# Moving the loads of h in the second product from SyncE's queue to ScalarE's, one ring place less ahead

## The chip, the cores and the metric

One core of one Trainium2 chip runs the whole program. The metric is the device time of one execution in microseconds. Three executions of the kernel before gave 1439.85, 1440.55 and 1441.56 us; their median is 1440.55 us. One more execution was profiled.

## The reference, cut to what matters

Two layers act on x (32 batches of 64 tokens, 512 values each, in float32), each added to its input:

```python
x = x + _L0_xattn_ref(_layernorm(x), ctx, Wq, Wk, Wv, Wo)   # attention, 32 heads
x = x + _L0_ffn_ref(_layernorm(x), c1_w, c2_w, w1, w2t)

# _L0_ffn_ref, for 2048 tokens xf of 512 values, INTER = 1792, SPARSITY = 32
inter = xf @ c1_w.T @ c2_w.T                     # scores, 1792 a token
idx = argmax over each block of 32 + jnp.arange(0, INTER, 32)
h = relu(einsum(w1[idx], xf))
out = einsum(h, w2t[idx])
```

The expression `argmax + arange` is kept as it stands: it picks a row for each of 56 blocks of a token. The kernel does the feed-forward layer densely. It forms h for all 1792 rows (the first product, xf by w1), makes a mask of the chosen rows from the scores, multiplies h by it and forms the second product, masked h by w2.

## The kernel before, in words

**Layout.** The 2048 tokens are 4 tiles T of 512. The 1792 rows of w1 and w2 are 14 chunks of 128 (NI = 14). The program has a part for projections, a part for attention, and at the end the feed-forward part, which works on a pair of token tiles at a time. `p` is the pair: 0 or 1. Each pass p has 7 jobs of the first product, which leave h in DRAM (`h_d`), and then 28 slots of the second product (14 chunks for each of the pair's two tiles). `number` counts the slots of both passes, 28p + slot; a slot's tile is T = number // 14 and its chunk is i = number % 14.

**Every product is three passes.** float32 operands are split into a high part (rounded) and a low part (the rest), and TensorE adds up high by high, high by low and low by high (lines 74, 75, 76). So ScalarE writes high parts by a copy, and VectorE or GpSimd writes low parts by a subtraction.

**A slot of the second product**, for a number n:
- a DMA brings h(n) from DRAM into one of four places of a ring, `hid` (`load_h`, line 1097, DMA on line 1103). It waits until the place's last user, `low_used(n - 4)`, is through, and until the job that wrote that h has landed in DRAM.
- `masks` (line 1363, matmuls on line 1376) spreads the chosen rows over the chunk, for two numbers at once; the wait for the transposed scores `chosenT` of a tile stands in the masks of its first chunk, number 0 or 14 of a pass.
- `use` (line 1282, VectorE, line 1286) multiplies h by the mask, `high_used` (line 1222, ScalarE, line 1226) writes its high part, `low_used` (line 1288, VectorE, line 1291) its low part.
- `down` (line 1380, TensorE) does 12 matmuls of 512 columns, three passes for each of 4 groups of 128 tokens, with w2's rows of the chunk.

VectorE and ScalarE work two numbers ahead: in slot s they do use(s + 2), high_used(s + 2) and low_used(s + 2), with numbers counted inside the pass. The masks of the numbers s + 3 and s + 4 stand at the end of each odd slot s, so the masks of 14 and 15 stand at the end of slot 11.

**Beside this, in the slots of the first tile**, the scores of the pair's second tile are still made: `choose` on VectorE (line 1268) writes the chosen rows as bfloat16 (line 1279), four pieces to a chunk of 128 tokens, and `transpose_chosen` (line 1106, DMA on line 1113) transposes a chunk by DMA into `chosenT`. The four transposes of the second tile stand in slots 0, 2, 6 and 9 (CHUNK_SLOT). ScalarE makes the high parts of w2's rows (`high_w2_row`, line 1196), one row a slot. In pass 0, from slot 10 on, the slots also hold the norm, the transposes and the sums of the next pair's tokens.

**The queues.** Each engine has its program written out by hand, and runs it in order. SyncE (SP) issues nearly all DMAs. In a slot its order is: a transpose if it is the turn, `load_w2` of the row six ahead (line 1126), `load_h` of number + 6, the weights of the next first product in slot 18 of pass 0, `load_res` (line 1132), `load_x` (line 1080), and after slots 13 and 27 the four stores of the output (line 1136). A wait in one of these holds all behind it. ScalarE issues only four loads of `wv` at the very start (line 516) and four stores of x1 (line 821). Its order in a slot: pieces of the next pair (pass 0, slots 17 to 21), high_used(s + 2), high_w2_row, more pieces, a root or two halves of the norm (`normalize_act`, line 1209).

Of the kernel before, what the change touches and what calls it, by code (L numbers as in the profile page):

```python
# [20 lines left out]
NI = INTER // P  # L21
# [911 lines left out]
class FeedForward(Products):  # L933
# [160 lines left out]
        sp.dma_start(self.h_d[2 * e + tile, self.weights_of(job)], self.qo[:, job % 2, tile]  # L1094
                     ).then_inc(self.q_stored[job % 2], 16)

    def load_h(self, sp, number):
        T, i = number // NI, number % NI
        job = self.job_of(number)
        wait(sp, self.used_low, number - self.H_RING + 1)  # L1100
        sp.wait_ge(self.q_stored[job % 2], 32 * (job // 2 + 1))
        half = slice(i // (NI // 2) * TT, (i // (NI // 2) + 1) * TT)
        sp.dma_start(self.hid[:, number % self.H_RING], self.h_d[T, i % (NI // 2), :, half]
                     ).then_inc(self.h_loaded[number % self.H_RING], 16)

    def transpose_chosen(self, sp, chunk):
# [292 lines left out]
def layer(nc, shared, x, ctxT, w_pairs, wv, wo, c1, c2, w1_pairs, w2, q_d, k_d, v_d, x1_d, h_d, out):  # L1399
    with ExitStack() as stack:  # L1400
# [72 lines left out]
        @block.sync  # L1473
        def _(sp):
            for i in range(4):
                pr.load_context(sp, 0, i)
            for i in range(4, 8):
                pr.load_context(sp, 0, i)
            for job in range(2):
                pr.load_w(sp, job)  # L1480
            for tile in range(2):
                pr.load_x(sp, tile)
            for e in GROUP_LIST:
                for v in range(pr.UNITS):
                    pr.store_v(sp, e, v)
                    if v == 1 and e > 0:
                        for tile in range(2):
                            pr.store_job(sp, pr.FIRST_JOB[e] - 1, tile)
                for job in range(pr.FIRST_JOB[e], pr.FIRST_JOB[e] + pr.JOBS[e]):
                    pr.load_w(sp, job + 2)  # L1490
                    if e == 0:
                        for i in (*pieces_of(job)[0], *pieces_of(job)[1]):
                            pr.load_context(sp, 1, i)
                    if e == 2 and job - pr.FIRST_JOB[2] in (0, 1):
                        pr.load_x(sp, 2 + job - pr.FIRST_JOB[2])
                    if job == CONSTANTS - 2:
                        ff.load_c1(sp)
                        ff.load_c2(sp)
                    if job == JOBS - 1:
                        at.load_k(sp, 1)  # L1500
                        at.load_wo(sp, 2)
                        at.load_v(sp, 1)
                    if pending(job) is not None:
                        for tile in range(2):
                            pr.store_job(sp, job - 1, tile)
                    part = job - MIXED + 9
                    if part in range(4):
                        at.load_q(sp, 0, part)
                    if part == 4:
                        at.load_k(sp, 0)  # L1510
                    if part == 5:
                        at.load_v(sp, 0)
                    if job == JOBS - 3:
                        for number in range(2):
                            at.load_wo(sp, number)
                    if job == JOBS - 2:
                        for pair in range(HG // 2):
                            at.load_q(sp, 1, pair)
            for tile in range(2):
                pr.store_job(sp, JOBS - 1, tile)  # L1520
            for k in range(TB, SLOTS + TB):
                u, j = k // TB, k % TB
                at.load_wo(sp, k - TB + at.WO_AHEAD + 1)
                for tile in range(2):
                    for r in range(TC):
                        if k == ROW_LOADS[tile][r]:
                            ff.load_x(sp, tile, r)
                if k in (SLOTS - 1, SLOTS):
                    ff.load_first_w(sp, k - SLOTS + 1)
                if j in range(HG // 2):  # L1530
                    at.load_q(sp, u + 1, j)
                if j == HG // 2:
                    at.load_k(sp, u + 1)
                    at.load_v(sp, u + 1)
                if u % GROUPS == 2 and j == 6 and u < at.STEPS:
                    at.load_x(sp, u // GROUPS)
            for p in range(2):
                for job in range(ff.FIRST_JOB[p], ff.FIRST_JOB[p] + ff.JOBS[p]):
                    i = ff.weights_of(job)
                    if i + 2 < ff.JOBS[p]:  # L1540
                        ff.load_w(sp, job + 2)
                    if i > 0:
                        for tile in range(2):
                            ff.store_job(sp, job - 1, tile)
                    if i in CHUNK_JOB:
                        ff.transpose_chosen(sp, 2 * TC * p + CHUNK_JOB.index(i))
                    if i == 3:
                        for row in range(3):
                            ff.load_w2(sp, NI * p + row)
                    if i == ff.JOBS[p] - 2:  # L1550
                        for number in range(ff.H_RING):
                            ff.load_h(sp, 2 * NI * p + number)
                    if i == ff.JOBS[p] - 1:
                        for row in range(3, 5):
                            ff.load_w2(sp, NI * p + row)
                        for tile in range(2):
                            ff.store_job(sp, job, tile)
                        ff.load_w2(sp, NI * p + 5)
                        for number in range(ff.H_RING, ff.H_RING + 2):
                            ff.load_h(sp, 2 * NI * p + number)  # L1560
                for slot in range(2 * NI):
                    number, T, i = 2 * NI * p + slot, 2 * p + slot // NI, slot % NI
                    if slot in CHUNK_SLOT:
                        ff.transpose_chosen(sp, 2 * TC * p + TC + CHUNK_SLOT.index(slot))
                    if slot + 6 < NI:
                        ff.load_w2(sp, NI * p + slot + 6)
                    if slot + ff.H_RING + 2 < 2 * NI:
                        ff.load_h(sp, number + ff.H_RING + 2)
                    if p == 0 and slot == LOAD_W_SLOT:
                        for job in range(ff.FIRST_JOB[1], ff.FIRST_JOB[1] + 2):  # L1570
                            ff.load_first_w(sp, job)
                    if i in range(3, 3 + TC):
                        ff.load_res(sp, T, i - 3)
                    if p == 0 and slot in range(TC):
                        ff.load_x(sp, 2, slot)
                    if p == 0 and slot - 7 in range(TC):
                        ff.load_x(sp, 3, slot - 7)
                    if i == NI - 1:
                        for c in range(TC):
                            ff.store_y(sp, T, c)  # L1580
            sp.wait_ge(ff.y_stored, 16 * TC * NT)
# [43 lines left out]
        def _(act):  # L1625
# [103 lines left out]
            for p in range(2):  # L1729
# [19 lines left out]
                for slot in range(2 * NI):  # L1749
                    number = 2 * NI * p + slot  # L1750
                    pieces = PIECE_SLOT.get(slot, ()) if p == 0 else ()
                    for piece in pieces[:1]:
                        ff.copy_xT(act, 1, piece)
                        ff.high_plain(act, 1, piece)
                    if slot + 2 < 2 * NI:
                        ff.high_used(act, number + 2)
                    if slot + 3 < NI:
                        ff.high_w2_row(act, NI * p + slot + 3)
                    for piece in pieces[1:]:
                        ff.copy_xT(act, 1, piece)  # L1760
                        ff.high_plain(act, 1, piece)
                    if p == 0:
                        if slot in ROOT_SLOT:
                            ff.root(act, ROOT_SLOT[slot])
                        for tile, r in NORM_SLOT.get(slot, ()):
                            ff.normalize_act(act, tile, r)
                        if slot in T_SLOT:
                            ff.copy_t(act, 2 + T_SLOT.index(slot))
                        if slot in SPLIT_SLOT:
                            ff.high_sums(act, 1, SPLIT_SLOT.index(slot))  # L1770
                        if slot == HIGH_W_SLOT:
                            ff.high_next_w(act)
# [356 lines left out]
```

## Time and profile before

| what | value |
|---|---|
| median of three runs | 1440.55 us |
| the profiled execution, its own time | 1440.71 us |
| its span | 1439.0 us |
| TensorE's granted clock in it | 1.00 (2.4 GHz) |
| busy share: PE, DVE, ACT, POOL | 99%, 63%, 55%, 34% |
| first second product (28 slots of pass 0) | about 1182 to 1277 us |
| second second product (28 slots of pass 1) | about 1352 to 1436 us |

PE is TensorE, DVE is VectorE, ACT is ScalarE, POOL is GpSimd, SP is SyncE; SPq and ACTq are the sequencers of SyncE and ScalarE as they issue DMAs. The span is measured from the first to the last recorded work; the execution's own time is 1.7 us longer. In the rows of the trace, the first number is the start in us from the span's start, the second the duration in us.

### The profile page before, as it was taken

Reading aid. Unit: us, or ns where it says so; the run is one execution under the profiler, and the core shown is the slowest. Engines: PE = TensorE matmul, PEld = TensorE weight load, DVE = VectorE, ACT = ScalarE, POOL = GpSimd, SP = SyncE. Lnnn points to the kernel's source line nnn. Section 1 sums busy time; section 2 is a strip of 40 time slices with the busy share of each in tenths; the row PEclk is TensorE's granted clock in tenths of the full one; section 3 lists DMA queues with packets and bytes.
Section 4 is the critical chain, followed back from the end, with each engine's and each line's share of the span. In section 5 each row is a group of like instructions: output and inputs, shape, how many; then the busy total and the mean of one; then the engine's idle time right before and its main releaser. Section 6 shows DMA issues by size and latency. Waiting matters only on the chain.

```text
span 1439.0 us, 21795 instructions
## 1 busy us (share of the span) xinstructions
PE 1421.1 (99%) x7046; PEld 1182.5 (82%) x7060; DVE 909.7 (63%) x1658; ACT 784.4 (55%) x2017; POOL 487.1 (34%) x446
## 2 busy tenths in 40 slices
PE   8999999999999999999999999999999999999999
PEld 6888888888888888888888888888887877778777
DVE  7646534524646566667666666677668877787864
ACT  5554455434446566666666666666665433544321
POOL 3572344604333033333333333333334324112230
PEclk9999999999999999999999999999999999999999
DMA  7436434445553555445354545445521769536773
GB/s 261 171 118 212 161 146 176 161 150 187 213 187 120 193 176 163 154 139 175 132 159 136 169 132 169 154 156 181 161 72 61 223 201 281 173 94 186 238 214 102
DMA packets 135151, 239.60 MB, mean 167 GB/s; under 512 B 38784, under 2 KB 55168, under 8 KB 134528
## 3 DMA queue, kind: packets, MB, share of 16 engines
q1 hardware_dynamic: 133888, 232.95, 49.2%
q10 hardware_dynamic: 1152, 5.24, 0.9%
q8 instruction: 60, 0.98, 0.3%
q14 instruction: 51, 0.42, 0.1%
HBM read 157.42 MB, written 73.40 MB: 160 GB/s over the span
## 4 chain that ended last, share of the span: by engine, by line
PE 94%; DVE 4%; issue 1%; ACT 1%; DMA 0%; ACTq 0%; DVEq 0%
PE bank L74 27%; PE bank L76 26%; PE bank L75 26%; PE bank L885 8%; PE bank L897 4%; PE bank L1360 1%; PE bank L1376 1%; PE bank L1334 0%; DVE ff_xf L236 0%; DVE ff_ops L289 0%; PE bank L621 0%; DVE pr_xf L236 0%; DVE pr_stats L293 0%; DVE ff_hid L1286 0%; DMA pr_xf<-ctxT 0%
## 5 line engine op out<-in xcount | busy, mean ns | idle before, releaser
L760 POOL TENSOR_TENSOR at_wo_s<-at_wo_raw,at_wo_s 128x512 fp32r<-128x512 f32 x128 | 165.3, 1291 | 426.9 <-ACT at_wo_s L805 426.9
L788 ACT ACTIVATE at_e<-bank,at_negmax 128x128 f32<-128x128 f32 x512 | 181.2, 366 | 168.4 <-DVE at_negmax L839 168.3
L74 PE MATMUL bank<-at_wo_s,at_o 128*128 128x512 f32 x512 | 221.7, 433 | 0.2 <-DVE at_o L831 0.2
L76 PE MATMUL bank<-at_wo_s,at_o 128*128 128x512 f32 x512 | 201.9, 394 | 0.0
L75 PE MATMUL bank<-at_wo_s,at_o 128*128 128x512 f32 x512 | 200.4, 391 | 0.0
L347 DVE SCALAR_TENSOR_TENSOR pr_qo<-bank,pr_qo 128x512 f32<-128x512 f32 x120 | 82.5, 688 | 175.4 <-PE bank L76 97.0
L268 ACT ACTIVATE pr_qo<-bank 128x512 f32<-128x512 f32 x160 | 95.6, 598 | 172.0 <-PE bank L76 170.8
L74 PE MATMUL bank<-pr_odd,pr_wop 128*128 128x512 f32 x400 | 158.5, 396 | 0.1
L76 PE MATMUL bank<-pr_odd,pr_wop 128*128 128x512 f32 x400 | 156.0, 390 | 0.0
L75 PE MATMUL bank<-pr_odd,pr_wop 128*128 128x512 f32 x400 | 155.8, 389 | 0.0
L831 DVE TENSOR_TENSOR at_o<-bank,at_o 128x512 fp32r<-128x512 f32 x128 | 88.4, 691 | 88.5 <-ACT at_o L779 88.5
L885 PEld LDWEIGHTS bank<-at_k,at_q 128*128 128x128 f32 x1024 | 133.7, 191 | 10.8 <-ACT at_e L788 0.5
L885 PE MATMUL bank<-at_k,at_q 128*128 128x128 f32 x1024 | 134.8, 274 | 0.0
L852 DVE TENSOR_TENSOR at_prob<-at_e,at_inverse 128x256 f32<-128x256 f32 x256 | 109.9, 429 | 8.7
L76 PEld LDWEIGHTS bank<-at_wo_s,at_o 128*128 128x128 f32 x512 | 96.0, 188 | 21.8
L850 DVE RECIPROCAL at_inverse<-at_total 128x2 f32<-128x2 f32 x256 | 42.4, 165 | 109.1 <-ACT at_e L788 108.3
L75 PEld LDWEIGHTS bank<-at_wo_s,at_o 128*128 128x128 f32 x512 | 97.2, 190 | 12.2
L74 PEld LDWEIGHTS bank<-at_wo_s,at_o 128*128 128x128 f32 x512 | 96.9, 189 | 12.0 <-issue 0.4
L213 POOL TENSOR_TENSOR pr_wraw<-pr_wraw 128x256 f32<-128x256 f32 x40 | 32.9, 822 | 216.5 <-DMA pr_wraw<-w_pairs 216.5
L788 ACT ACTIVATION_READ_ACCUMULATOR at_e<-bank,at_negmax 128x1 f32 x512 | 104.4, 204 | 0.0
L779 ACT ACTIVATE at_o<-bank 128x512 fp32r<-128x512 f32 x128 | 77.0, 602 | 27.5 <-PE bank L76 26.5
L74 PE MATMUL bank<-ff_w_s,ff_used_s 128*128 128x512 f32 x224 | 90.9, 406 | 0.5 <-DVE ff_used_s L1291 0.5
(146 smaller groups left out, 3249.0 us busy)
## 6 DMA issues: line engine op xcount, KB each, us to landing
q_d<-pr_qo SPq DMA_DIRECT2D x64, 512.0 KB, 2.6
at_q<-q_d SPq DMA_DIRECT2D x64, 512.0 KB, 3.5
at_wo_raw<-wo SPq DMA_DIRECT2D x128, 256.0 KB, 2.6
pr_wraw<-w_pairs SPq DMA_DIRECT2D x40, 512.0 KB, 3.4
h_d<-ff_ho SPq DMA_DIRECT2D x28, 512.0 KB, 2.9
ff_hid<-h_d SPq DMA_DIRECT2D x56, 256.0 KB, 3.6
v_d<-pr_vo SPq DMA_DIRECT2D x32, 256.0 KB, 2.0
k_d<-pr_qo SPq DMA_DIRECT2D x16, 512.0 KB, 2.9
```

Source lines behind the costliest of these rows:

```text
L74: nc.tensor.matmul(out, sh, mh, start=start, stop=False, skip_group_check=read_between)
L75: nc.tensor.matmul(out, sh, ml, start=False, stop=False, skip_group_check=read_between)
L76: return nc.tensor.matmul(out, sl, mh, start=False, stop=stop, skip_group_check=read_between)
L268: self.nc.scalar.activation(self.qo_part(job, head, tile), self.of_bank(job, self.bank_a(job)), ACT.Copy, scale=self.scale(job)).then_inc( ...
L347: self.nc.vector.scalar_tensor_tensor(part, of, self.scale(job), part, ALU.mult, ALU.add).then_inc(added, 1)
L760: self.nc.gpsimd.tensor_tensor(to[:, 1], self.wo_raw[:, number % 2], to[:, 0], ALU.subtract).then_inc(self.wo_low, 1)
L779: self.nc.scalar.activation(self.o[u % 2][:, 0, :, j * L:(j + 1) * L], self.o_ps[:].rearrange("p (h t) -> p h t", h=HG), ACT.Copy).then_in ...
L788: last = self.nc.scalar.activation(self.e[:, i], self.s_ps[:, i * KEYS:(i + 1) * KEYS], ACT.Exp, bias=self.negmax[:, i:i + 1], accum_out=s ...
L831: self.nc.vector.tensor_tensor(part[:, 1], self.o_ps[:].rearrange("p (h t) -> p h t", h=HG), part[:, 0], ALU.subtract).then_inc(self.o_low, 1)
L852: self.nc.vector.tensor_tensor(self.prob[:, rows], self.e[:, rows], self.inverse[:, rows].unsqueeze(2).to_broadcast([P, 2, KEYS]), ALU.mul ...
L885: last = self.nc.tensor.matmul(self.s_ps[:, i * KEYS:(i + 1) * KEYS].rearrange("p (k t) -> p k t", k=2), self.q[u % 2][:, i, j], self.k[u ...
L897: last = self.nc.tensor.transpose(self.pT_ps[:, i * P:(i + 1) * P], self.prob[:, i], self.shared.ident[:])
```

## The change

In the slots of the second product, the loads of h are issued by ScalarE instead of SyncE. A load stands right behind high_used(number + 2) and is for number + 5 (H_RING = 4), where SyncE's was for number + 6. It is there in slots 1 to 22, where SyncE's was in slots 0 to 21, so the same 22 numbers (6 to 27 of a pass) are loaded. The first six loads of each pass stay with SyncE, among the jobs of the first product. The waits of a load stay the same two.

```diff
-    def load_h(self, sp, number):
+    def load_h(self, queue, number):
         T, i = number // NI, number % NI
         job = self.job_of(number)
-        wait(sp, self.used_low, number - self.H_RING + 1)
-        sp.wait_ge(self.q_stored[job % 2], 32 * (job // 2 + 1))
+        wait(queue, self.used_low, number - self.H_RING + 1)
+        queue.wait_ge(self.q_stored[job % 2], 32 * (job // 2 + 1))
         half = slice(i // (NI // 2) * TT, (i // (NI // 2) + 1) * TT)
-        sp.dma_start(self.hid[:, number % self.H_RING], self.h_d[T, i % (NI // 2), :, half]
+        queue.dma_start(self.hid[:, number % self.H_RING], self.h_d[T, i % (NI // 2), :, half]
                      ).then_inc(self.h_loaded[number % self.H_RING], 16)
...
@@ SyncE, a slot of the second product
                     if slot + 6 < NI:
                         ff.load_w2(sp, NI * p + slot + 6)
-                    if slot + ff.H_RING + 2 < 2 * NI:
-                        ff.load_h(sp, number + ff.H_RING + 2)
...
@@ ScalarE, a slot of the second product
                     if slot + 2 < 2 * NI:
                         ff.high_used(act, number + 2)
+                    if 0 < slot < 2 * NI - ff.H_RING - 1:
+
+                        ff.load_h(act, number + ff.H_RING + 1)
                     if slot + 3 < NI:
                         ff.high_w2_row(act, NI * p + slot + 3)
```

## Rows read from the trace of the kernel before

**Rows 1.** Windows: busy time of the two second products' first-tile stages.

```profile
1185.00:1221.00 36.00, 34.40 (x150) 27.08 (x152) 28.91 (x47) 12.38 (x21) 17.02 (x11) 1.00 1.08 277
1350.00:1383.00 33.00, 32.86 (x145) 26.18 (x147) 27.37 (x44) 11.97 (x21) 15.85 (x10) 1.00 0.92 266
```

**Rows 2.** Timeline of PE (in brackets: idle before, and its releaser).

```profile
1216.72 0.39 PE L74 MATMUL bank<-ff_w_s,ff_used_s 128*128 128x512 f32 x1
1221.25 0.59 PE L1376 MATMUL bank<-ff_chosenT,ff_leader 128*128 128x512 bf16 x2 [1.64 <-issue]
1236.99 1.06 PE L1334 MATMUL bank<-sh_ident,ff_x 128*128 128x128 f32 x8 [0.24 <-issue]
```

**Rows 3.** Timeline of SP, pass 0: the transposes of slots 6 and 9.

```profile
1202.41 6.38 SPq L1113 DMA_TRANSPOSE ff_chosenT<-ff_chosen  x1
...
1212.36 0.38 SPq L1080 DMA_DIRECT2D ff_x<-x_d  x1
1212.84 5.69 SPq L1113 DMA_TRANSPOSE ff_chosenT<-ff_chosen  x1
```

**Rows 4.** Line 1113: the slot-9 transposes of pass 0 and pass 1, issue and landing.

```profile
L1113 SPq DMA_TRANSPOSE ff_chosenT<-ff_chosen x1: 5689/5689/5689, 1212.8 to 1212.8; - x1
DMA to landing us min/median/max: 8.3/8.3/8.3
...
L1113 SPq DMA_TRANSPOSE ff_chosenT<-ff_chosen x1: 1523/1523/1523, 1381.7 to 1381.7; - x1
DMA to landing us min/median/max: 4.3/4.3/4.3
```

**Rows 5.** Timeline of DVE: chooses before two transposes, use(11), statistics, use(14).

```profile
1198.99 0.63 DVE L1279 TENSOR_TENSOR ff_chosen<-bank,ff_top 128x448 bf16<-128x448 f32 x1
1210.32 0.68 DVE L1286 SCALAR_TENSOR_TENSOR ff_hid<-bank,ff_hid 128x512 f32<-128x512 f32 x1
1211.66 0.63 DVE L1279 TENSOR_TENSOR ff_chosen<-bank,ff_top 128x448 bf16<-128x448 f32 x1
1219.46 1.28 DVE L293 BATCH_NORM_STATS2 ff_stats<-ff_x 128x6 f32<-128x512 f32 x2
1221.94 0.69 DVE L1286 SCALAR_TENSOR_TENSOR ff_hid<-bank,ff_hid 128x512 f32<-128x512 f32 x1 [1.20 <-PE bank L1376]
```

**Rows 6.** Line 1103, issue ns and landing: all loads, then the one at 1198.98.

```profile
L1103 SPq DMA_DIRECT2D ff_hid<-h_d x56: 319/382/1273, 1165.0 to 1417.2; - x56
DMA to landing us min/median/max: 2.5/3.6/7.6
...
L1103 SPq DMA_DIRECT2D ff_hid<-h_d x1: 971/971/971, 1199.0 to 1199.0; - x1
```

**Rows 7.** Timeline of ACT: a slot of attention with a DMA, one without.

```profile
664.39 0.61 ACT L798 ACTIVATE at_probT<-bank 128x512 fp32r<-128x512 f32 x1
664.49 0.34 ACTq L821 DMA_DIRECT2D x_d<-at_x  x1
664.87 0.65 ACT L805 ACTIVATE at_wo_s<-at_wo_raw 128x512 fp32r<-128x512 f32 x1
...
669.13 0.61 ACT L798 ACTIVATE at_probT<-bank 128x512 fp32r<-128x512 f32 x1
669.60 0.65 ACT L805 ACTIVATE at_wo_s<-at_wo_raw 128x512 fp32r<-128x512 f32 x1
```

**Rows 8.** Start of the program: SP and ACT issue at once.

```profile
0.80 0.39 SPq L507 DMA_DIRECT2D pr_xf<-ctxT  x1
...
L516 ACTq DMA_DIRECT2D pr_wv_raw<-wv x1: 407/407/407, 0.8 to 0.8; - x1
```

**Rows 9.** Timeline of ACT, pass 0: slot 6, then slot 16.

```profile
1202.31 0.63 ACT L1226 ACTIVATE ff_used_s<-ff_hid 128x512 fp32r<-128x512 f32 x1 [2.79 <-DVE ff_hid L1286]
...
1234.85 0.63 ACT L1226 ACTIVATE ff_used_s<-ff_hid 128x512 fp32r<-128x512 f32 x1 [1.42 <-DVE ff_hid L1286]
1235.38 1.50 ACT L1213 ACTIVATE ff_x<-ff_x,ff_shift,ff_rstd 128x512 f32<-128x512 f32 x2
```

## The prediction

> **What bounds the kernel now.** TensorE does, nearly everywhere. The windows show it busy in 32.86 of 33 us of the second pass's first-tile slots, and in 34.40 of 36 us of the same slots of the first pass [rows 1]. So a change to the queues can win only where TensorE stands still. The timeline of TensorE shows where the missing 1.6 us are: one idle stretch of 1.64 us, ended by the masks of line 1376 at 1221.25 us [rows 2]. Those are the masks of numbers 14 and 15. They are the first to read the second tile's transposed scores, so they wait for the last of four transposes by DMA. They were due at 1221.25 - 1.64 = 1219.6 us. That transpose was issued at 1212.84 and landed 8.3 us later, at 1221.1 us, while the same transpose of the second pass landed after 4.3 us, in time [rows 3, 4].
>
> Why was it late? Its four pieces were chosen at 1211.66 + 0.63 = 1212.3 us [rows 5], so SyncE came to it only 0.55 us late. The rest is backlog: 8.3 - 4.3 = 4.0 us of it. The transpose of slot 6 held SyncE for 6.38 us, until 1208.8 us, and then SyncE pushed eight loads of 256 KB into the queue, one each 0.48 us (3.9 us in all), right ahead of the last transpose [rows 3]. In this stage the 16 DMA engines moved 277 GB/s at a share of 1.08, which I read as full [rows 1]; at that rate a load takes 262 KB / 277 GB/s = 0.95 us.
>
> **The change, part by part.**
>
> *SyncE loses 22 loads a pass.* Each is 0.38 us and about 0.10 us up to the next issue [rows 3, 6]. Slots 0 to 5 had six ahead of the slot-6 transpose: 6 x 0.48 = 2.9 us. That transpose would be reached at 1202.41 - 2.9 = 1199.5 us; its pieces are there at 1198.99 + 0.63 = 1199.6 [rows 5], so it starts 2.8 us earlier. Three more loads went between it and the last one (1.4 us). SyncE then stands before the last transpose at 1212.84 - 2.8 - 1.4 = 1208.6 us and waits for the pieces until 1212.3. So the issue moves by only 0.55 us; what moves more is the backlog. SyncE's five other loads of that stretch are in by 1208.5 instead of 1212.8, and ScalarE adds h(13) and h(14) at its own pace, near 1209 and 1212. Six or seven loads of 0.95 us from 1206.4 on are through by about 1212.5, which leaves at most 1 us of backlog. Landing: 1212.3 + 4.3 + 1.0 = 1217.6 us, 2 us ahead of 1219.6. The wait goes.
>
> *What is late next.* VectorE is in two statistics from 1219.46 to 1220.7, and use(14), which began at 1221.94 after the masks, can then begin at 1220.7: 1.24 us earlier, not 1.64 [rows 5]. The additions to the output behind it feed TensorE at the change of tiles; VectorE's chain there had no spare time. So I count 1.4 us, between 1.24 and 1.64.
>
> *ScalarE gains 22 issues a pass, and their waits.* The wait for low_used(n + 1) is no wait: VectorE runs low_used(n + 1) before use(n + 2), for which high_used(n + 2), ahead of the load, has already waited. The stores of h that the other wait asks for were issued before the slots begin. Behind the load are high_w2_row, pieces, halves of the norm and the next high_used. No load of h stands in ScalarE's queue before. The nearest rows are its stores in attention: one began 0.10 us into an ACTIVATE and took 0.34 us, and the next ACTIVATE came 0.48 us after the first, against 0.47 in a slot without it [rows 7]. So an issue hides below the running ACTIVATE, at 0.01 us. Here high_used gives 0.53 us of cover [rows 9], and 0.10 + 0.10 for two waits + 0.38 = 0.58 us would show 0.05 us. From below the price is 0; from above it is the longest issue of a plain load that such a full stage shows, 0.97 us [rows 6]. I take 0.05, which is nearest to ScalarE's own rows. It matters only where ScalarE is on TensorE's path, slots 16 to 21 of the first pass, where TensorE already waited 0.24 us for ScalarE's norm [rows 2, 9]; some of the six loads meet idle time, so 0.1 us in all. In the other slots ScalarE waits 1.4 to 2.8 us for the next use, which is the cover [rows 9].
>
> *One place less ahead.* The load of h(11) moves from 1201.3 to about 1202.31 + 0.6 = 1202.9 us [rows 9]. With the longest landing seen, 7.6 us [rows 6], it is there at 1210.5, for a use that began at 1210.32 [rows 5]. Even so down(11) starts only at 1216.72 [rows 2]. Behind the start of the use come 0.6 us for it, 1.2 for a choose and 0.7 for the low part: 2.6 us, so 3.8 us are to spare. The others have more. Price 0, between 0 and 0.2.
>
> *The second pass* has no such wait (32.86 of 33 us), so it gives nothing.
>
> **Sum.** -1.4 + 0.1 = -1.3 us. The profiled execution took 1440.71 us (span 1439.0); it would take 1439.4. It stands 0.16 us above the median, so the median would be 1440.55 - 1.3 = 1439.25; I say 1439.2 us, 0.09% less. A measurement here can tell about 0.2%, 2.9 us, so this counts as no change.
>
> **The rivals.**
>
> A, as above: 1439.2 us, with the runs' own spread of 0.9 us 1438.3 to 1440.1.
>
> B, **the engines are the limit, not SyncE's order.** The stage was at a share of 1.08 [rows 1]; the same bytes must pass ahead of the last transpose, from whichever queue, and loads from a second queue mix with it. Then it still needs 8.3 us and gains only the 0.55 us of its issue: 1440.55 - 0.5 = 1440.0 us. Against B: SyncE would stand before the last transpose with 3.7 us to spare, in which the engines work the backlog off. The Trainium skill (DMA: Bandwidth & Descriptors, section on issuing engines not being separate DMA queues) says the same as B: DMAs of several engines run on the same 16 DMA engines, and only issue time is saved. By that rule alone the sum would be B's.
>
> C, **ScalarE's issues aren't hidden**, the case on the slower side. Place: slots 16 to 21 of the first pass, 1234.85 us on, where TensorE's transposes wait for ScalarE's norm [rows 2, 9]. Price: six loads at 0.48 us are 2.9 us, less the 1.4 gained: 1442.0 us. At 0.97 each it is 5.8 - 1.4: 1445.0 us. It decides from 1.4 / 6 = 0.23 us unhidden a load; more than 0.2% slower needs (2.9 + 1.4) / 6 = 0.72. Against it are ScalarE's own rows [rows 7].
>
> D, **ScalarE is held by SyncE's transposes.** If the two queues could not issue at once, the load of slot 6 would stand behind a transpose of up to 6.38 us [rows 3]. low_used(11) ends some 3.8 us ahead of down(11), as worked out above [rows 2, 5]; a full hold exceeds that by 2.6 us: 1440.55 - 1.4 + 2.6 = 1441.8 us. Against it: at the program's start both queues issued from 0.80 us on, 0.39 and 0.41 us each, as fast as alone [rows 6, 8]. The Trainium skill (Perfetto Trace Analysis, section on the HWDGE DMA instruction) has the descriptor generator locked for exclusive use during an issue. The start of this trace doesn't show such a lock between the two queues.
>
> **How the numbers follow.** A 0.58, B 0.22, C 0.11, D 0.06, something not listed that gains more 0.03. The range 1438.0 to 1441.9 holds A, B, nearly all of D and what C gives up to 0.46 us a load; it leaves out the rest of C, the unlisted and the tails of the runs, some 0.15 in all. Faster by over 0.2% needs 2.9 us, more than the found waits give: 0.05. Slower by over 0.2% is C's upper part and a bit for surprises: 0.05. Within: 0.90.
>
> **What would show it.** Right: the masks of 14 and 15 with no idle time before them; the slot-9 transpose issued at 1212.3 and landed within 6.5 us; SyncE waiting before it; ScalarE's high_used to the next ACTIVATE still 0.53 to 0.6 us apart. For B: landing after 1219.6. For C: more than 0.24 us of TensorE's idle time near 1237 and new ones up to 1254. For D: issues of ScalarE's queue that take over 1 us. A median outside 1438.3 to 1440.1, or a gain from another place, would make the forecast wrong.

## The result, and the profile after

The changed kernel takes 1446.74 us (median of six runs, 1443.45 to 1447.85). The kernel before, run beside it, takes 1441.32 us (six runs, 1439.85 to 1441.56). The ratio is 1.0033 with a 95% interval of 1.0023 to 1.0043: slower by 0.33%, 5.4 us. The prediction had said 1439.2 us and a range of 1438.0 to 1441.9.

The profiled execution has a span of 1445.6 us, 6.6 more than before. Of these, 0.94 us were there before the second product began: the same matmul of the last job starts at 1179.75 us where it started at 1178.81. So times of after, up to 1220 us, are read with 0.94 us taken off. The timeline of TensorE shows where the rest is:

```profile
1220.16 0.39 PE L76 MATMUL bank<-ff_w_s,ff_used_s 128*128 128x512 f32 x1
1225.41 1.01 PE L1376 MATMUL bank<-ff_chosenT,ff_leader 128*128 128x512 bf16 x2 [4.87 <-DMA ff_chosenT<-ff_chosen]
1225.87 0.99 PE L74 MATMUL bank<-ff_w_s,ff_used_s 128*128 128x512 f32 x1
1226.65 0.63 PE L75 MATMUL bank<-ff_w_s,ff_used_s 128*128 128x512 f32 x1
...
1233.87 0.38 PE L1376 MATMUL bank<-ff_chosenT,ff_leader 128*128 128x512 bf16 x1
```

It is the same wait as before, ahead of the masks of 14, but 4.87 us long where it was 1.64 [rows 2]. Behind it, matmuls of 512 columns start 0.43 us apart instead of 0.23. The windows of after say why. Each row gives the length, then the busy time and the number of instructions of PE, PEld (loading of weights), DVE, ACT and POOL, and at its end the granted clock, the DMA share and GB/s:

```profile
1210.00:1215.00 5.00, 4.93 (x23) 3.90 (x23) 3.76 (x7) 1.40 (x3) 1.66 (x1) 1.00 1.22 132
1215.00:1220.00 5.00, 5.00 (x24) 4.13 (x23) 1.33 (x2) 1.15 (x2) 1.11 (x1) 1.00 1.04 318
1220.00:1225.00 5.00, 0.54 (x3) 0.12 (x1) 4.30 (x7) 1.26 (x2) 1.44 (x2) 0.85 1.19 227
1225.00:1230.00 5.00, 4.58 (x11) 3.48 (x12) 2.83 (x11) 0.83 (x2) 0.00 (x0) 0.50 0.50 179
1230.00:1235.00 5.00, 4.93 (x21) 3.83 (x21) 2.83 (x6) 0.63 (x1) 0.00 (x0) 0.97 0.35 134
```

TensorE's clock fell to 0.50 (1.2 GHz) and came back at about 1230 us. It fell while TensorE stood still, since the window from 1220 us on already has a mean of 0.85. The same two views of before, the windows and then the timeline of PE, at the next masks:

```profile
1220.00:1225.00 5.00, 3.75 (x17) 3.07 (x18) 3.07 (x11) 0.84 (x2) 0.00 (x0) 1.00 0.88 286
...
1227.37 0.38 PE L1376 MATMUL bank<-ff_chosenT,ff_leader 128*128 128x512 bf16 x1
```

There the clock stayed at 1.00. All six executions of the changed kernel have a mean clock of 0.998, so the fall belongs to each of them. It isn't unknown to the kernel before: of 47 further executions of it, taken beside the experiments, four have a mean clock of 0.998 or 0.999, and they took 1442.37 to 1444.89 us. No trace of them was kept. From the late masks to the next ones it took 1233.87 - 1225.41 = 8.46 us in the changed kernel, and 1227.37 - 1221.25 = 6.12 us before. So the loss is (4.87 - 1.64) + (8.46 - 6.12) = 3.23 + 2.34 = 5.6 us, which is the 5.66 us that the two spans differ behind the start. The idle time further on is as before (0.25 us at the first transposes of the next tokens, where it was 0.24 [rows 2]).

What TensorE waited for is the transpose of slot 9. Line 1113 of after, the transposes of slots 6 and 9:

```profile
L1113 SPq DMA_TRANSPOSE ff_chosenT<-ff_chosen x1: 6722/6722/6722, 1202.3 to 1202.3; - x1
DMA to landing us min/median/max: 15.2/15.2/15.2
...
L1113 SPq DMA_TRANSPOSE ff_chosenT<-ff_chosen x1: 7614/7614/7614, 1213.3 to 1213.3; - x1
DMA to landing us min/median/max: 12.1/12.1/12.1
```

The last one lands 12.1 us after its issue instead of 8.3 [rows 4], and the one of slot 6 took 15.2 us. The windows above show the DMA engines at a share of 1.22 from 1210 to 1215 us while they move only 132 GB/s. The DMA view of that time, and of one microsecond of the second pass in the same kernel, when a transpose runs alone (q1 is SyncE's queue, q10 ScalarE's; a packet under 512 bytes is nearly always one of a transpose):

```profile
DMA packets 1650, 0.78 MB, mean 129 GB/s; under 512 B 1446, under 2 KB 1446, under 8 KB 1650
q1 hardware_dynamic: 1484, 0.48, 87.3%
q10 hardware_dynamic: 166, 0.30, 31.5%
...
DMA packets 1115, 0.29 MB, mean 285 GB/s; under 512 B 1115, under 2 KB 1115, under 8 KB 1115
q1 hardware_dynamic: 1115, 0.29, 125.5%
```

The first lines are 1210 to 1216 us: 1446 small packets in 6 us, 241 a us, with 28 packets a us of ScalarE's queue between them. The last two are 1370 to 1371 us: 1115 small packets in one us. While a few plain loads of the other queue were in flight, the transpose of slot 6 went at a fifth of that quiet rate, and the plain loads crawled as well: the load that ScalarE issued at 1205.71 landed after 11.5 us, and SyncE's loads behind the transpose after 9.1 to 10.6 us.

A quiet stretch is not the fair rival, though. The same transpose in the kernel before, with one queue in use, is the first line, 1207 to 1211 us. Then come 1208 to 1216 us of after, and 1222 to 1224 us of after, when the transpose of slot 9 ran:

```profile
DMA packets 1891, 0.72 MB, mean 179 GB/s; under 512 B 1755, under 2 KB 1755, under 8 KB 1891
...
DMA packets 2086, 1.03 MB, mean 129 GB/s; under 512 B 1800, under 2 KB 1800, under 8 KB 2086
q10 hardware_dynamic: 208, 0.36, 26.7%
...
DMA packets 921, 0.45 MB, mean 227 GB/s; under 512 B 797, under 2 KB 797, under 8 KB 921
q10 hardware_dynamic: 137, 0.25, 63.9%
```

So the packets of the slot-6 transpose took 8 us where they had taken 4, with fewer GB/s in all. This is a factor of two, not of five. And the crawl doesn't come with every overlap: the slot-9 transpose had 797 small packets in 2 us, 399 a us, beside 69 a us of ScalarE's queue, more of them than the 28 beside which slot 6 crawled. Some 2 of the 3.3 us by which slot 9 landed later than before were there when its packets began. Slot 6 landed at 1217.5 us (1216.5 on before's time scale, where it had been 1211.2), and slot 9's packets, behind it in the queue, ran from about 1220 to 1225 us where they had run from 1217 to 1221.

Two things the profile of after shows beside this. ScalarE issued while SyncE was in a transpose of 6.72 us, each load in 0.33 us, without delay to the ACTIVATE behind it. The timeline of SP, then of ACT:

```profile
1202.27 6.72 SPq L1113 DMA_TRANSPOSE ff_chosenT<-ff_chosen  x1
...
1203.26 0.63 ACT L1226 ACTIVATE ff_used_s<-ff_hid 128x512 fp32r<-128x512 f32 x1 [2.09 <-DVE ff_hid L1286]
1203.32 0.33 ACTq L1103 DMA_DIRECT2D ff_hid<-h_d  x1
1203.80 0.61 ACT L1207 ACTIVATE ff_w_s<-ff_w_raw 128x512 fp32r<-128x512 f32 x1
1205.65 0.63 ACT L1226 ACTIVATE ff_used_s<-ff_hid 128x512 fp32r<-128x512 f32 x1 [1.24 <-DVE ff_hid L1286]
1205.71 0.33 ACTq L1103 DMA_DIRECT2D ff_hid<-h_d  x1
```

And SyncE came to the last transpose with time to spare, as forecast: it waited from 1211.8 us until the pieces were there and issued at 1213.26.

### The profile page after: what moved, and what is told of

Read it like the earlier page. It is cut to its first block, busy times and chain, and to the rows that moved or that the text cites. A ratio compares the mean times of both kernels' runs of the same rounds, so it can differ in the third digit from the quotient of the medians.

```text
span 1445.6 us, 21795 instructions
## 1 busy us (share of the span) xinstructions
PE 1424.3 (99%) x7046; PEld 1184.9 (82%) x7060; DVE 909.6 (63%) x1658; ACT 784.3 (54%) x2017; POOL 487.7 (34%) x446
## 4 chain that ended last, share of the span: by engine, by line
PE 93%; DVE 4%; issue 1%; DMA 1%; ACT 1%; ACTq 0%; DVEq 0%
PE bank L74 26%; PE bank L76 26%; PE bank L75 26%; PE bank L885 8%; PE bank L897 4%; DMA ff_chosenT<-ff_chosen 1%; PE bank L1376 1%; PE bank L1360 1%; PE bank L1334 0%; DVE ff_xf L236 0%; DVE ff_ops L289 0%; DVE pr_xf L236 0%; PE bank L621 0%; DVE pr_stats L293 0%; DVE ff_hid L1286 0%
```

## The experiments

My theory after the result: plain loads in a second queue slow the small packets beside them. In theory Q any small packets suffer, in theory X only those of transposes. Its rivals: ScalarE's issue time (S), the shorter distance (L), SyncE's pace, and for the second part of the loss the question whether the clock matters (K) or only the idle time (N).

**In all experiments a plain copy stands in place of the transpose by DMA**: the same 1792 runs of 256 bytes, from SBUF to SBUF, not transposed. The masks that TensorE then makes are other ones; all work else is the same. No variant that keeps the transposes was measured: neither the shorter distance in SyncE's queue, nor SyncE's old pace, nor ScalarE's loads behind the last transpose alone, nor extra loads beside transposes. The numbers of lines move a little in the variants; the masks of line 1376 stand on lines 1377 to 1379 there.

```diff
-        sp.dma_start(self.chosenT[T % 2][:, :, c * P:(c + 1) * P], self.chosen[:, chunk % 2], transpose=True
+        sp.dma_start(self.chosenT[T % 2][:, :, c * P:(c + 1) * P],
+                     self.chosen[:, chunk % 2].rearrange("p (i k) -> p i k", k=P)
                      ).then_inc(self.cT_loaded[chunk % 2], 16)
```

**s0 and s1: both kernels with copies.** The base is the kernel before.

> The kernel before, but the 16 transposes by DMA of the chosen rows are plain copies from SBUF to SBUF of the same bytes in the same runs of 256 bytes (1792 a copy), untransposed; the masks are thereby other masks, all work else is the same. It is the base for the experiments with copies. If a copy loads the DMA engines as a transpose does, the one of slot 9 in the first pass lands after 6 to 9 us, TensorE still waits 0 to 1.7 us before the masks of 14, and the ratio to the kernel before is 0.998 to 1.001.

> The changed kernel with the same 16 copies in place of the transposes (other masks, all work else the same). Theory Q (two queues: small packets of one queue crawl while plain loads of another queue are in flight, whatever the small packets are): the copies of slots 6 and 9 land 3 us or more later than in s0, and it is slower than s0 by 2 to 6 us. Rival X (it is the transposing itself that suffers beside plain traffic of another queue): the copies land as in s0 or earlier, and the kernel is as fast as s0 or up to 1.6 us faster. Rival S (ScalarE's issue time): slower than s0 by 1 to 3 us with idle time of TensorE at 1235 to 1255 us and none before the masks of 14.

s0: 1439.94 us, ratio to the kernel before 0.9996 (0.9986 to 1.0005). s1: 1440.07 us, ratio 0.9995 (0.9986 to 1.0005). When the transposes are copies, the change costs nothing that shows, and the 5.4 us are gone. Line 1113 of s0, slots 6 and 9, then TensorE's masks:

```profile
L1113 SPq DMA_DIRECT2D ff_chosenT<-ff_chosen x1: 599/599/599, 1203.1 to 1203.1; - x1
DMA to landing us min/median/max: 8.8/8.8/8.8
...
L1113 SPq DMA_DIRECT2D ff_chosenT<-ff_chosen x1: 599/599/599, 1213.1 to 1213.1; - x1
DMA to landing us min/median/max: 7.8/7.8/7.8
...
1220.95 0.59 PE L1377 MATMUL bank<-ff_chosenT,ff_leader 128*128 128x512 bf16 x2 [0.59 <-issue]
```

In the full stage of the first pass the copies of slots 6 and 9 landed after 8.8 and 7.8 us (transposes: 8.8 and 8.3), and TensorE waited 0.59 us. A copy in a quiet stretch of s0, at 1322.1 us, took 4.5 us, and three others in the jobs of that pass 4.7 to 4.8, where the transposes took 4.8 to 5.3. So a copy is a fair stand-in in the queue of before. In s1 they landed after 10.5 and 4.2 us, and TensorE did not wait at all before the masks of 14: the timeline lists them, and those before them, without idle time. The slot-6 copy thus took 1.7 us longer than in s0, which X hadn't asked; but it was issued 1.6 us earlier and landed at the same time, 1212.0 against 1211.9 us. Further on stands a short wait for VectorE's additions, which s0 doesn't have.

```profile
1215.37 0.61 PE L1377 MATMUL bank<-ff_chosenT,ff_leader 128*128 128x512 bf16 x2
1221.27 0.61 PE L1377 MATMUL bank<-ff_chosenT,ff_leader 128*128 128x512 bf16 x2
...
1229.45 0.50 PE L74 MATMUL bank<-ff_w_s,ff_used_s 128*128 128x512 f32 x1 [0.22 <-DVE ff_x_res L1302]
```

That is the mechanism that I had forecast, with copies and on a smaller wait: from the masks at the end of slot 9 to the first transposes of the next tokens it took 22.45 us in s0 and 21.88 in s1. The 0.57 us are too few to show in the times. And small packets of a copy do not crawl beside ScalarE's queue. The DMA view of s1, 1208 to 1209 us, and then the four microseconds of the slot-6 copy in s0 (1207 to 1211) and in s1 (1206 to 1210):

```profile
DMA packets 573, 0.30 MB, mean 299 GB/s; under 512 B 485, under 2 KB 485, under 8 KB 573
q1 hardware_dynamic: 474, 0.13, 56.8%
q10 hardware_dynamic: 99, 0.17, 53.9%
...
DMA packets 1947, 0.91 MB, mean 229 GB/s; under 512 B 1709, under 2 KB 1709, under 8 KB 1947
...
DMA packets 2196, 1.25 MB, mean 312 GB/s; under 512 B 1812, under 2 KB 1812, under 8 KB 2195
q10 hardware_dynamic: 228, 0.42, 34.5%
```

485 small packets a us beside 99 of the other queue, 299 GB/s together; the slot-6 transpose had 241 beside 28, at 129 GB/s. A copy in that place needed 4 us with the second queue as without it, the transpose 8 instead of 4. This speaks for X against Q. It also shows that neither the distance (L) nor ScalarE's issues (S) cost anything by themselves; that the distance or the pace makes a transpose slow, as they don't a copy, is not excluded.

**n0 and n1: without the eight copies in the slots.** The masks of each pair's second tile read the first tile's rows; the copies in the jobs stay. The waits that counted the copies are changed to fit, which the cut below leaves out.

```diff
-                    if slot in CHUNK_SLOT:
-                        ff.transpose_chosen(sp, 2 * TC * p + TC + CHUNK_SLOT.index(slot))
...
-            last = self.nc.tensor.matmul(self.m_bank(number + chunk)[:], self.leader[:], self.chosenT[T % 2][:, i + chunk],
+            last = self.nc.tensor.matmul(self.m_bank(number + chunk)[:], self.leader[:], self.chosenT[0][:, i + chunk],
```

> s0 without the eight copies that stand in the slots of the second product (the masks of each pair's second tile read the first tile's rows instead). No wait is left before the masks of 14: about 1.6 us faster than the kernel before, ratio 0.9985 to 0.9992.

> s1 without the same eight copies. Theories Q and X: nothing is left that the loads from ScalarE could disturb, so it is as fast as n0, within 0.05%. Rival S (ScalarE's issues cost by themselves, in slots 16 to 21 of the first pass): slower than n0 by 1 to 3 us, 0.07 to 0.2%.

n0: 1439.70 us, ratio 0.9995 (0.9985 to 1.0004). n1: 1439.63 us, ratio 0.9994 (0.9984 to 1.0003). They are alike, 1.1 us below the kernel before where I had expected 1.6, and their spans are 1437.6 and 1437.3 us. TensorE's idle time at the first transposes of the next tokens is the same in both:

```profile
1235.46 1.07 PE L1336 MATMUL bank<-sh_ident,ff_x 128*128 128x128 f32 x8 [0.24 <-issue]
...
1235.25 1.06 PE L1336 MATMUL bank<-sh_ident,ff_x 128*128 128x128 f32 x8 [0.25 <-issue]
```

The first is n0, the second n1. ScalarE's 44 issues, six of them in its densest slots, cost nothing that shows: S falls, and with it rival C of the prediction, whose 2.9 us are more than the 1.4 us that each interval leaves to either side.

**d1 and d2: a longer wait, made by hand, in s1.** The masks of 14 also wait for the last loads of x for tile 3, which SyncE holds back.

```diff
+            if number == NI:
+                pe.wait_ge(self.x_loaded[1], 16 * TC * 2)
...
                     if p == 0 and slot - 7 in range(TC):
+                        if slot == 10:                                   # d1; in d2 slot == 9
+                            sp.wait_ge(ff.out_done, 12)
+                        if slot == 10:                                   # d2 alone
+                            sp.wait_ge(ff.x_loaded[1], 16 * (2 * TC - 1))
                         ff.load_x(sp, 3, slot - 7)
```

> s1 (the changed kernel with copies) with one wait made longer: in the first pass SyncE holds the load of x for tile 3, group 3 until down(11) is done, and the masks of 14 wait for that load to land. TensorE then idles for one landing, 2.5 to 3.5 us, in the place where the changed kernel idled 4.87. Theory K (part of the loss is TensorE's clock, which falls after a long idle stretch): at this length I expect no or a short fall, and 2.5 to 4 us more than s1. Rival N (only the idle time counts): the same here.

> The same with two loads one after the other (group 2 after down(11), group 3 after group 2 has landed): TensorE idles 5 to 6.5 us before the masks of 14. Theory K: the granted clock falls to 0.5 behind the idle stretch, as it did in the changed kernel, and the kernel is slower than s1 by the idle time and some 2 us more, 7 to 9 us. Rival N: slower by the idle time alone, 5 to 6.5 us, with the clock at 1.00.

d1: 1445.03 us, ratio 1.0030 (1.0019 to 1.0042). d2: 1448.23 us, ratio 1.0054 (1.0039 to 1.0069). Against s1's 0.9995 these are 0.35% and 0.59%, 5.0 and 8.5 us. TensorE's timeline of d1, then the windows of d1:

```profile
1224.41 1.01 PE L1379 MATMUL bank<-ff_chosenT,ff_leader 128*128 128x512 bf16 x2 [3.54 <-DMA ff_x<-x_d]
...
1220.00:1225.00 5.00, 1.46 (x7) 0.72 (x5) 1.89 (x3) 0.05 (x1) 0.00 (x0) 0.83 0.34 107
1225.00:1230.00 5.00, 5.00 (x13) 3.83 (x13) 3.04 (x10) 0.83 (x2) 0.00 (x0) 0.50 0.15 54
1230.00:1235.00 5.00, 4.98 (x22) 3.53 (x20) 3.17 (x6) 1.19 (x2) 0.00 (x0) 0.99 0.45 157
```

I had expected no or a short fall of the clock in d1. It fell as in the changed kernel: 3.54 us of idle time, then matmuls 0.43 us apart until 1229.9, some eleven of them, at 0.20 us each 2.2 us. N would give 3.5 us for d1, K 5.7; measured are 5.0. Each of the two ratios has an interval of about 1.5 us to either side, so the times of d1 alone don't tell N from K; the granted clock and the distance of the matmuls do. In d2, TensorE idled 6.24 us, and only five matmuls ran slow, since the clock was back at 1229.7 us:

```profile
1226.77 1.01 PE L1379 MATMUL bank<-ff_chosenT,ff_leader 128*128 128x512 bf16 x2 [6.24 <-DMA ff_x<-x_d]
...
1229.29 0.63 PE L75 MATMUL bank<-ff_w_s,ff_used_s 128*128 128x512 f32 x1
1229.71 0.45 PE L76 MATMUL bank<-ff_w_s,ff_used_s 128*128 128x512 f32 x1
1230.00 0.39 PE L74 MATMUL bank<-ff_w_s,ff_used_s 128*128 128x512 f32 x1
```

The lowest time of d2, 1447.39 us, is 6.7 us above the highest of s2 (1440.71 us, below, taken on the same chip), more than its idle time. So a wait here of about 3.5 us, with copies and no crawling transfer, already makes a loss of the size that was seen. K stands.

**s2: SyncE keeps the loads of h, one slot later.**

```diff
-                    if slot + ff.H_RING + 2 < 2 * NI:
-                        ff.load_h(sp, number + ff.H_RING + 2)
+                    if 0 < slot < 2 * NI - ff.H_RING - 1:
+                        ff.load_h(sp, number + ff.H_RING + 1)
```

> The kernel before with copies (s0), the loads of h still from SyncE but one slot later, for number + 5, in slots 1 to 22: the changed kernel's distance in the old queue. If the distance costs nothing: as s0, within 0.1%, no use on VectorE waiting for a load of h. Rival L (the distance costs): slower than s0 by 1 to 3 us, with waits of VectorE for loads of h in the first pass.

s2: 1439.83 us, ratio 0.9995 (0.9986 to 1.0004). As s0, so L falls, with copies. VectorE's use waits twice for a load of h, 1.0 us in total, and TensorE doesn't notice. The profile shows more: the slot-9 copy, issued at 1212.7, landed after 4.8 us, and TensorE had no idle time before the masks of 14. From the masks at the end of slot 9 to the next tokens' transposes it took 21.86 us, as in s1. The small gain of the change doesn't need the second queue.

**s3 and s4: SyncE's pace, and ScalarE only behind the copies.** s3 is s1 with SyncE's old waits kept; s4 is s0 with ScalarE issuing from slot 11 on.

```diff
+                    if slot + ff.H_RING + 2 < 2 * NI:                    # s3
+                        wait(sp, ff.used_low, number + 3)
...
+                    if slot < 10:                                        # s4, SyncE, against the changed kernel
+                        ff.load_h(sp, number + ff.H_RING + 2)
...
-                    if 0 < slot < 2 * NI - ff.H_RING - 1:
+                    if 10 < slot < 2 * NI - ff.H_RING - 1:               # s4, ScalarE
```

> s1 (loads of h from ScalarE, copies), but SyncE still waits in each slot for low_used(number + 2), without a load. If the gain seen in s1 came from SyncE running ahead and the backlog draining, the slot-9 copy lands later than s1's 4.2 us, 6 us or more, and TensorE idles 0.3 us or more before the masks of 14. If it came from the loads of h being out of SyncE's queue or later, it lands after 4 to 5 us and nothing idles.

> s0, with ScalarE issuing only the loads from number 16 on (slots 11 to 22) and SyncE those before. The stretch before the masks of 14 should be as in s0: the slot-9 copy lands after 7 to 8.5 us and TensorE idles 0.3 to 1 us. Behind it, in slots 16 to 21, no new idle time (0.24 us at the first transposes of the next tokens, as before), if ScalarE's issues are hidden.

One execution each: 1440.27 and 1439.93 us, beside 1441.19 for the kernel before. So only their traces count. In s3 the slot-9 copy landed after 4.4 us and TensorE did not idle, so the gain doesn't come from SyncE running ahead. In s4 it landed after 7.6 us and TensorE waited 0.37 us, then 0.25 us at the next tokens' transposes, about as s0. The wait before the masks of 14 is there in s0 and s4, which load number + 6 up to slot 9, and gone in s1, s2 and s3, which load number + 5, from either queue. So in these five traces the gain goes with the distance. That one load of h less stands ahead of the slot-9 copy, and those before it come a slot later, is the likely reason.

**p1: extra loads beside copies, in a quiet place.** Four loads of 256 KB into a free buffer at each of the second pass's copies in the jobs: from ScalarE's queue in jobs 1 and 3, from SyncE's ahead of the copy in job 4 and behind it in job 5. The cut shows the loads and not the four places.

```diff
+    def extra_loads(self, queue, before, count):
+        queue.wait_ge(self.y_stored, 16 * TC * 2)
+        queue.wait_ge(self.extra, 32 + 16 * before)
+        for c in range(count):
+            queue.dma_start(self.x_res[:, c], self.x1_d[0, :, c]).then_inc(self.extra, 16)
```

> s0 with 16 extra loads of 256 KB into a buffer that is free then, four at each of the four copies in the second pass's jobs. In jobs 1 and 3 the four loads come from ScalarE's queue, in job 4 from SyncE's ahead of the copy, in job 5 from SyncE's behind it. Theory X (plain packets of two queues share the engines well; only transposing ones suffer): in jobs 1 and 3 the copy lands no later than in job 4, within 1 us, and the small packets run at 600 a us or more. Theory Q (any small packets crawl beside another queue): 3 us or more later than in job 4, with 300 small packets a us, as the transposes of the changed kernel had.

One execution, 1440.01 us. The copies landed after 8.9 and 9.1 us beside ScalarE's loads, 7.5 us behind SyncE's own, and 4.9 us ahead of them. The copy beside the other queue is 1.4 to 1.6 us later than the one that stands behind the same bytes: more than the 1 us that X allowed, and about half of the 3 us that Q asked. Once the small packets were running they were not slow, 881 of them between 1297 and 1298 us with 43 packets of ScalarE's queue beside. So the times fall between the two theories. I read the difference as what sharing costs a copy, since the small packets show no crawl.

## Why the prediction was wrong

- **The step that failed** is the landing of the last transpose, "Landing: 1212.3 + 4.3 + 1.0 = 1217.6 us". It took 4.3 us from a transpose that ran with one queue in use, and added backlog by bytes. In the changed kernel, transposes ran beside loads of a second queue, and landed after 15.2 and 12.1 us. The trace of before had no transpose beside ScalarE's queue, so this was an unknown that had to be bounded from above; I bounded it by bytes (rival B) and gave 8.3 us as the worst. The measured 12.1 lies outside. Ahead of it, "so it starts 2.8 us earlier" for the slot-6 transpose was too much: it was issued at 1202.27 us, 1201.3 on before's time scale, 1.1 us earlier. SyncE's issues had grown longer (4.70 us for the slot-2 transpose, where it was 3.33 before), and it was still issuing when the pieces were there, at 1201.16 us.
- **Rival B** had the right place, a last transpose not earlier than before, and the wrong size. The page that I had named there (the Trainium skill, DMA: Bandwidth & Descriptors) says in its section on queues, rings and completion order that a DMA engine takes packets from its queues in turn. The runs fit this for copies, which shared the engines at 299 GB/s. For the slot-6 transpose, with 129 GB/s in all beside the other queue, it doesn't explain the fall: turns alone don't say why the sum goes down.
- **The price of a late mask** was left out altogether. I had priced only cases in which the wait shrinks. An idle stretch of 4.87 us cost itself and 2.3 us of halved clock. d1 shows it with 3.54 us of idle time, while the 1.64 us in the trace of before left the clock at 1.00.
- **SyncE's gain of time** was right in kind: it stood before the slot-9 transpose and waited for the pieces, and issued as soon as they were there, at 1213.26 us (1212.3 on before's time scale, as forecast).
- **The vanishing wait** was right for copies (s1: landed after 4.2 us, no idle time), and n0, n1 and s1 are 0.7 to 1.1 us below the kernel before, which their intervals don't tell from nothing. The 1.4 us of the sum were thus never seen. That something else is late next was right: n0, n1, s1, s2 and s3 all have a wait of 0.21 to 0.24 us for VectorE's additions. The reason that I had given for the vanishing wait was partly wrong: s3 keeps SyncE's pace and has the same effect, and s2 has it without a second queue.
- **ScalarE's issues at 0.05 us** fit: n0 and n1 differ by 0.07 us in the median. Rival C is out.
- **One place less ahead at price 0** fits, with copies (s2). In the changed kernel, one use did wait 3.4 us for a load of h; that load was among those that crawled beside the slot-6 transpose.
- **Rival D**, queues that can't issue at once: no. ScalarE issued in 0.33 us in the midst of SyncE's transposes. The rule that I set beside it, an exclusive lock on the descriptor generator (the Trainium skill, Perfetto Trace Analysis, section on the HWDGE DMA instruction), is not seen between these two queues in that trace.

What stays open: that the late transposes and the clock make the loss is shown, and that it takes transposes is shown by s1, which differs from the changed kernel in them alone. That it is the second queue that slows them, and not the distance or SyncE's pace, is argued from the traces and from copies; with transposes no run separates the three. What sets off the crawl isn't known either, since slot 9 ran at 399 small packets a us beside more of ScalarE's packets than slot 6, and the slot-6 transpose of the kernel before had a microsecond of 62 packets and 39 GB/s (1208 to 1209 us) with one queue. In the second pass of the changed kernel the transposes of the slots landed after 7.2, 6.3, 6.0 and 4.4 us (5.4, 6.0, 6.0 and 4.3 before), although ScalarE's loads were near them; there the stage has eight loads of x fewer. A kernel with the transposes in which SyncE keeps the loads at the shorter distance (s2's edit) may be the better one, and wasn't measured.

## What to carry to other kernels

When a transfer moves to another queue, look for what it will now run beside, not only for what it leaves behind. Here plain loads came to run beside transposes, and landings that I had bounded at 8.3 us took 12.1. Before taking time off a wait of TensorE that already exists, price what happens if it gets longer, because a stretch of 3.5 us idle cost 5 us here. And if a load only has to get out of the way of something urgent, try it one slot later in the same queue first: with copies that gave all that the second queue gave (s2).

## What the runs showed of the hardware

- Transposes by DMA from SyncE's queue ran at 1115 packets of 256 bytes a us in a quiet stretch. In the full stage the slot-6 transpose ran at 439 a us with one queue in use (before, 1207 to 1211 us), and in the changed kernel at 241 a us while 28 packets a us of ScalarE's queue were served (1210 to 1216 us); all traffic together fell to 129 GB/s at a DMA share of 1.19. The slot-9 transpose of the same profile ran at 399 a us beside 69 of ScalarE's queue (1222 to 1224 us).
- A plain copy with the same 1792 small packets kept 485 a us beside 99 packets of the other queue, with 299 GB/s together. Issuing it held SyncE for 0.60 us, where a transpose held it for 1.5 to 7.6; but in the full stage the issue of the plain load behind the copy then took up to 5.55 us (s0, 1203.74 us).
- ScalarE's DMA issues took 0.33 us each inside the 0.53 us of a running ACTIVATE, even while SyncE was busy issuing a transpose, and 44 of them made a difference of 0.07 us in the median (n1 against n0).
- TensorE's granted clock went from 1.00 to 0.50 within idle stretches of 3.54 (d1), 4.87 (after) and 6.24 us (d2), stayed at 1.00 over the one of 1.64 (before), and was back at about 1230 us each time. In d2 the low clock fell more into the idle time, so that fewer matmuls ran slow.
